# Self-attention and the context's key/value projection as one stage

### Which function is being tuned?

```python
def _L0_attn_ref(h):                       # self-attention, 32 heads of 16, 8 key/value heads
    qkv = (h @ w_qkv.T + b_qkv).reshape(B, S, 8, 4 + 2, 16)
    q, k, v = qkv[:, :, :, :4], qkv[:, :, :, 4], qkv[:, :, :, 5]
    q, k = _rope(q, cos, sin), _rope(k, cos, sin)      # k, v repeated 4 times
    scores = where(causal, einsum('bqhd,bkhd->bhqk', q, k) / 16, finfo.min)
    return softmax(scores) @ v @ w_dense.T + b_dense
def _L0_xattn_ref(h, ctx):                 # cross-attention, 32 heads of 128, 8 key/value heads
    q, k, v = h @ Wq, ctx @ Wk, ctx @ Wv   # 512 -> 4096, 1024, 1024
    q, k = rope(q, pos), rope(k, pos)
    return softmax(where(mask == 0, -1e9, q @ k.T / sqrt(128))) @ v @ Wo
x = x + _L0_attn_ref(_layernorm(x))
x = x + _L0_xattn_ref(_layernorm(x), ctx)
x = x + _L0_ffn_ref(_layernorm(x))
```

### Which lines change?

`self_attention` and `cross_keys_values` become one function, `self_attention_and_keys_values`. In each of its four turns, 16 projections of the context (8 of keys, 8 of values) are placed between the 16 softmax units; the weights Wk and Wv are loaded and split again in every turn, in 16 pieces. Self-attention's keys are projected once for all eight key/value heads and spread to the layout that the heads need by DMAs through DRAM, so that a turn has five projections of queries and keys instead of eight. Head masks are applied when the query is split, on 64 partitions per pair of heads; the causal mask is added in PSUM by a matmul; the maximum is taken from PSUM. The tables cosx and sinx are kept in DRAM scratch during the stage, and read back at its end.

```diff
-        self_attention(nc, at, io, locals())
-        cross_keys_values(nc, at, io, locals())
+        self_attention_and_keys_values(nc, at, io, locals())
...
-        psQ, psS, psP, psO = ps[0:2], ps[2:4], ps[4:6], ps[6:8]
+        psQ, psS, psP, psO = ps[0:3], ps[3:5], ps[5], ps[6:8]
...
-        PROJ = (10, 11, 11, 13, 14, 15, 17, 18)
+        PROJ = (-5, -4, 0, 4, 8)
+        SPREAD = (-2, -1, 3, 7)
+        CT = (4, 4, 5, 5)
+        KEY = (6, 7, 9, 10, 13, 15, 18, 19)
+        VALUE = (5, 6, 7, 9, 13, 14, 15, 17)
+        SPLIT = (2, 2, 3, 3, 3, 4, 7, 8, 10, 10, 11, 11, 11, 12, 14, 16)
...
+            unit("softmax", 0)
+            unit("turn", 1)
+            put("krope", KEY, 1)
+            unit("pv", 2)
             unit("norm", 4, 8, 2)
...
+            put("w", SPLIT)
+            put("ct", CT)
+            put("ck", KEY)
+            put("cs", (4,))
+            put("v", (V,))
+            put("v32", (V32,))
+            put("proj", PROJ)
...
+                if kind == "spread":                                   # sync engine
+                    if n == 0:
+                        sp.dma_start(rscr[:, :], kc[:, :]).then_inc(s_kd.sem, 16)
+                        sp.wait_ge(s_kd.sem, s_kd.at(i, 0))
...
+                            sp.dma_start(dst[o:o + 32, :], src).then_inc(s_ka[n % 2].sem, 16)
...
                 if kind == "score":                                    # TensorE
+                    nc.tensor.matmul(psS[g][:, :], m["ident_b"][:, :], cm, start=True, stop=False)
...
-                                last = split3(nc, psS[n % 2][:, COL(t, hp, b):COL(t, hp, b) + S],
-                                              qm_h[:, q:q + P], qm_l[:, q:q + P],
-                                              r16["ka_h"][:, kk:kk + S], r16["ka_l"][:, kk:kk + S], True, True)
+                                last = split3(nc, psS[g][:, COL(t, hp, b):COL(t, hp, b) + S],
+                                              qm_h[rows, q:q + P], qm_l[rows, q:q + P],
+                                              ka[rows, kk:kk + S], ka[rows, kk + GT:kk + GT + S],
+                                              False, (t, hp, b) == (1, 1, 1))
                 if kind == "turn":
                     pe.wait_ge(s_exp.sem, s_exp.at(i, n))
-                    pe.wait_ge(s_pl.sem, s_pl.back(i, n, 2))
+                    pe.wait_ge(s_pl.sem, s_pl.back(i, n, 1))
...
                 if kind == "softmax":                                  # ScalarE
-                    nc.scalar.activation(pr[:, o:o + 512], pr[:, o:o + 512], ACT.Exp, scale=SCALE_SELF).then_inc(s_exp.sem, 1)
+                    if n % 2 == 0:
+                        for c in range(8):
+                            last = nc.scalar.activation(pr[:, o + c * S:o + (c + 1) * S], psS[0][:, c * S:(c + 1) * S],
+                                                        ACT.Exp, bias=mx[:, c:c + 1])
+                    else:
+                        act.wait_ge(s_sub.sem, s_sub.at(i, n // 2))
+                        nc.scalar.activation(pr[:, o:o + 512], pr[:, o:o + 512], ACT.Exp).then_inc(s_exp.sem, 1)
...
+                if kind == "w":                                        # GpSimd
+                    nc.gpsimd.tensor_tensor(lo, raw_of(n), hi.bitcast(F32), ALU.subtract).then_inc(w_lo.sem, 1)
...
-                if kind == "mask":                                     # VectorE
-                    mask_heads(lambda dst, src, h: nc.vector.tensor_scalar(dst, src, h, None, ALU.mult), "qa_h", qm_h, n
-                               ).then_inc(s_qmh.sem, 1)
+                if kind == "rope_lo" and n > 0:
+                    for h in range(HPG):
+                        last = nc.vector.scalar_tensor_tensor(head(qm_l, j, h), batches(t1[:, o:o + GT]),
+                                                              m["hmask"][:, h:h + 1], head(qm_h, j, h),
+                                                              ALU.mult, ALU.subtract)
```

More of the change, by code:

```diff
@@ L211, in build @@
             for k2 in range(2):
-                chunks.append((tabv[:, 2 * k2:2 * k2 + 2, :], (2, 256), tab_h[:, k2 * 512:k2 * 512 + 512],
-                               tab_l[:, k2 * 512:k2 * 512 + 512]))
+                tabs = [w[:, k2 * 512:k2 * 512 + 512].rearrange("p (k n) -> p k n", k=2) for w in (tab_h, tab_l)]
+                chunks.append((tabv[:, 2 * k2:2 * k2 + 2, :], (2, 256), *tabs))
+            wqkv = io["w_qkv"].rearrange("(k p) n -> p k n", p=P)
             for k in range(KT):
[L215 to L220, removed]
+                chunks.append((wqkv[:, k, 0:512], None, wqk_h[:, k * 640:k * 640 + 512], wqk_l[:, k * 640:k * 640 + 512]))
+            keys = [w[:, :].rearrange("p (k n) -> p k n", n=640)[:, :, 512:640] for w in (wqk_h, wqk_l)]
+            chunks.append((wqkv[:, :, 512:640], (KT, P), *keys))
+            chunks.append((wqkv[:, :, 640:768], (KT, P), *(w[:, :].rearrange("p (k n) -> p k n", k=KT) for w in (wv_h, wv_l))))
             for k in range(KT):
@@ new lines, in self_attention_and_keys_values @@
+    cosx, sinx, kscr, vscr, cscr, rscr = (m[n] for n in ("cosx", "sinx", "kscr", "vscr", "cscr", "rscr"))
+    LOW, HIGH = m["LOW"], m["HIGH"]
+    xt_h, xt_l = at("xta_h", LOW, [KT * GT], F32R), at("xta_l", LOW + 8, [KT * GT], F32R)
+    on = at("ona", LOW + 16, [GROUP * D], F32)
+    ct_h, ct_l = at("cta_h", LOW + 24, [KT * P], F32R), at("cta_l", LOW + 26, [KT * P], F32R)
+    qm_h, qm_l = at("qm_h", LOW + 28, [2 * 2048], F16), at("qm_l", LOW + 36, [2 * 2048], F16)
+    ka = at("ka", LOW + 44, [2 * 2 * GT], F16)
@@ L407, in unit, with put @@
                         steps.append((kind, n, ahead))
-            unit("norm", 4, 8, 2)
[L410 to L416, removed]
-            unit("score", -1)
[L418 to L425, removed]
-            unit("dense", 16, 4)
[L427 to L430, removed]
+            def put(kind, places, lag=0, only=None):
+                for n, place in enumerate(places):
+                    for ahead in range(2):
+                        if place + lag == s - ahead * UNITS and only in (None, n):
+                            steps.append((kind, n, ahead))
+            unit("softmax", 0)
+            unit("turn", 1)
+            put("krope", KEY, 1)
+            unit("pv", 2)
+            unit("norm", 4, 8, 2)
+            put("v_turn", (V_TURN,))
+            unit("score", -1)
+            put("rope", PROJ, 1)
+            put("rope_lo", PROJ, 2)
+            put("spread", SPREAD)
+            put("cv", VALUE)
+            for n in range(4):
+                put("lnT", LN_T, only=n)
+                put("ln", LN, only=n + 1)
+                put("ln_lo", LN_T, only=n)
+            unit("y", 17, 4)
+            unit("dense", 16, 4)
+            put("ln", LN, only=0)
+            put("w", SPLIT)
[5 more added lines that the diff above has]
+            put("proj", PROJ)
+        USES = ("lnT", "v", "v_turn", "proj", "dense", "y", "ct", "ck", "cv")
+        uses = [x for x in steps if x[0] in USES]
+        assert len(uses) % 3 == 0 and all(ahead == 1 for _, _, ahead in uses[-3:])
         def turn_steps(i):
@@ L438, in readers, with program @@
         def readers(kind, n):
-            return {"lnT": (s_xl, n), "v": (s_v32, n), "v_turn": (s_vl, n), "proj": (s_t1, n), "dense": (s_cl, n), "y": (s_xr, n)}[kind]
+            return {"lnT": (s_xl, n), "v": (s_v32, n), "v_turn": (s_vl, n), "proj": (s_t1, n), "dense": (s_cl, n),
+                    "y": (s_xr, n), "ct": (x_cl, n), "ck": (k_t1, n), "cv": (v_s, n)}[kind]
         class Products:
             def __init__(self, i):
-                self.turn = i
-                self.uses = [x for x in turn_steps(i) if x[0] in ("lnT", "v", "v_turn", "proj", "dense", "y")]
+                self.turn, self.run = i, turn_steps(i)
             def __getitem__(self, use):
-                return psQ[self.uses.index(use) % 2]
+                return psQ[uses.index(use) % 3]
             def last_reads(self, use):
[L452 to L455, removed]
-                    return [(signal.sem, signal.at(self.turn + ahead, event))]
-                return [(s_t1.sem, s_t1.at(self.turn + 1, -1)), (s_cl.sem, s_cl.at(self.turn, -1)),
-                        (s_xr.sem, s_xr.at(self.turn, -1))]
-        def program(eng, step):
+                n, turn = uses.index(use) - 3, self.turn
+                while n >= 0 and uses[n] not in self.run:
+                    n -= 3
+                if n < 0:
+                    n, turn = max(k for k in range(len(uses)) if k % 3 == n % 3), turn - 1
+                kind, event, ahead = uses[n]
+                signal, event = readers(kind, event)
+                return signal.sem, signal.at(turn + ahead, event)
+        def program(eng, step, before_last=lambda: None):
             def turn(i):
@@ L477, in turned, with tile_of, head, batches @@
             return bank[:, :].rearrange("p (c d) -> p c d", d=HD_SELF)
-        COL = lambda t, hp, b: ((t * 2 + hp) * 2 + b) * S
```

(222 more changed lines are left out.)

509 lines of the change are left out of this document (174 added, 335 removed).

### What does the profiler show before the change?

The page is one execution under the profiler, slowest core; times in us unless marked ns, Lnnn a source line. Parts: engine busy times, 40 slices in busy tenths (PEclk is TensorE's granted clock), DMA queues, the critical chain, the costliest instruction groups (busy, mean ns, idle before and its releaser), DMA issues. The chain is left out here.

```text
span 2122.5 us, 36664 instructions
## 1 busy us (share of the span) xinstructions
PE 1833.2 (86%) x12128; PEld 1372.0 (65%) x12128; DVE 1435.3 (68%) x2299; ACT 1135.7 (54%) x2779; POOL 688.5 (32%) x606
## 2 busy tenths in 40 slices
PE   3767676866799959999999999999999968999998
PEld 2556565655677747777777777777777744555555
DVE  6698887968544555556656566665566657878776
ACT  2556464645444436555556555565555536666664
POOL 0444343432022212222222222222222204666665
PEclk9768787875899979999999999999999979999999
DMA  6000000000432221111102011110110021111102
GB/s 201 1 2 1 2 1 1 2 1 2 139 116 105 89 87 40 31 40 40 40 10 62 17 44 35 40 40 30 40 40 20 11 80 31 41 50 40 40 0 80
DMA packets 80907, 89.56 MB, mean 42 GB/s; under 512 B 10800, under 2 KB 55984, under 8 KB 80688
## 3 DMA queue, kind: packets, MB, share of 16 engines
q1 hardware_dynamic: 75824, 86.85, 12.8%
q10 hardware_dynamic: 4992, 1.49, 0.3%
HBM read 67.34 MB, written 20.97 MB: 42 GB/s over the span
## 5 line engine op out<-in xcount | busy, mean ns | idle before, releaser
L1356 POOL TENSOR_TENSOR swx<-swx,sinx 128x512 f32<-128x512 f32 x128 | 165.7, 1295 | 276.2 <-ACT swx L1307 276.2
L114 PE MATMUL psX<-wo_h,ot_h 128*128 128x512 f32 x512 | 209.3, 409 | 38.1 <-DVE x_res L1417 38.1
L1324 ACT ACTIVATE pr_x<-psX,mx_x 128x64 f32<-128x64 f32 x512 | 152.7, 330 | 136.9 <-DVE mx_x L1397 136.6
L114 PE MATMUL psX<-xtx_h,wq_h 128*128 128x512 f32 x512 | 214.1, 418 | 3.9 <-issue 3.9
L1362 POOL TENSOR_TENSOR pr_x<-pr_x,rinv_x 128x512 f32<-128x512 f32 x64 | 66.9, 1046 | 455.8 <-DVE rinv_x L1403 455.8
L1315 ACT ACTIVATE q_h<-t1x 128x512 f16<-128x512 f32 x128 | 80.8, 631 | 238.0 <-DVE t1x L1385 238.0
L115 PE MATMUL psX<-xtx_l,wq_h 128*128 128x512 f32 x512 | 201.9, 394 | 0.0
L116 PE MATMUL psX<-xtx_h,wq_l 128*128 128x512 f32 x512 | 201.8, 394 | 0.0
L115 PE MATMUL psX<-wo_l,ot_h 128*128 128x512 f32 x512 | 200.3, 391 | 0.0
L116 PE MATMUL psX<-wo_h,ot_l 128*128 128x512 f32 x512 | 200.0, 391 | 0.0
L1591 PE MATMUL psF<-xtf_h,wgu 128*128 128x512 f16 x448 | 173.8, 388 | 7.2 <-issue 2.8
(11 more groups left out here) (201 smaller groups left out, 5248.1 us busy)
## 6 DMA issues: line engine op xcount, KB each, us to landing
v_scratch<-v_out SPq DMA_DIRECT2D x32, 256.0 KB, 2.2
k_scratch<-k_out SPq DMA_DIRECT2D x32, 256.0 KB, 2.5
stage_x<-in_wq SPq DMA_DIRECT2D x32, 256.0 KB, 2.7
k_x<-k_scratch SPq DMA_DIRECT2D x32, 256.0 KB, 3.3
v_x<-v_scratch SPq DMA_DIRECT2D x32, 256.0 KB, 3.4
stage_x<-in_wo SPq DMA_DIRECT2D x32, 256.0 KB, 2.8
x_res<-in_x SPq DMA_DIRECT2D x4, 1024.0 KB, 13.8
ctx_in<-in_ctx SPq DMA_DIRECT2D x16, 256.0 KB, 3.8
```

Of the source, the lines that this page charges most:

```text
L114: nc.tensor.matmul(out, wh, xh, start=first, stop=False)
L1324: last = nc.scalar.activation(pr[:, o:o + S], psS[n][:, c * S:(c + 1) * S], ACT.Exp, bias=mx[:, n * 8 + c:n * 8 + c + 1], accum_out=sums[: ...
L1356: nc.gpsimd.tensor_tensor(sw[:, o:o + GT], sw[:, o:o + GT], sinx[:, c:c + GT], ALU.mult).then_inc(s_t2.sem, 1)
```

### How fast was the old version?

| | before |
|---|---|
| median of 3 runs | 2124.41 us (2123.61 to 2124.62) |
| the profiled execution's own time | 2124.25 us |
| its span | 2122.5 us |
| TensorE (PE) busy | 1833.2 us, 86% |
| VectorE (DVE) busy | 1435.3 us, 68% |
| ScalarE (ACT) busy | 1135.7 us, 54% |
| GpSimd (POOL) busy | 688.5 us, 32% |
| mean granted TensorE clock | 0.922 of full speed |

### What was expected?

TensorE was taken as the limit: 126 us a turn, about 110 at a higher clock, 130 with waits, against 169. Four turns save about 156 us, about 35 are given back, net about 125 of 2124: 2000 us, range 1935 to 2065.

### What happened to the run time?

Run time went up by 9.4%.

The changed kernel took 2325.9 us (median of 4 runs, 2321.5 to 2328.3) against 2124.5 us before (2123.6 to 2126.8): ratio 1.0944, interval 1.0923 to 1.0965. It is 201 us slower, where 2000 us had been predicted.

The account below looks back on a forecast made before the run.

Parts of the forecast that it names:

- The forecast of busy time per turn of 512 tokens: Merged turn: VectorE 75 us, ScalarE 92, GpSimd 51, TensorE 126 at the old clock.
- The head masking: Self-attention: the change removes 39.6 us of masking on VectorE, its costliest work, and 27.1 us on ScalarE.
- the forecast's 46 us of key and value products: TensorE in a merged turn: 46 us added in the sum 85 - 8 + 3 + 46 = 126 us.
- with some waits in the softmax chain I take 130 us a turn: Merged stage: TensorE becomes the limit, and a turn takes 130 us with some waits, against 169 for both stages before.
- a fuller TensorE would hold a higher clock: TensorE in a merged turn: about 110 us instead of 126 if the fuller engine holds a higher clock.
- the extra splits: Merged stage: weight splitting is added in every turn, listed without a size of its own.
- The strongest way to the other side: Merged stage: in-order queues make every unit wait for a round trip; turn about 175 us, 2160 us; slower 0.06.
- the forecast's 21 us a turn: ScalarE: 64 added exponentials of 64 columns a turn at 0.33 us, about 21 us against 5 for the whole-row form.

### Why was the prediction wrong?

**The outcome and its main cause.** The changed kernel took 2325.9 us against 2124.5. The main cause is the place of one short VectorE step in the new order: TensorE's value product waited 260 us in 31 places for the normalisation of the previous pair of units, which was queued behind the next unit's softmax. With the normalisation put at the head of its step, 111 us of that wait were left and the kernel took 2221.2 us; with it one step earlier, and nothing else changed, the wait fell to 2.3 us and the time to 2171.7 us: 154 of the 201 us lost. That is less than the 258 us of wait removed: TensorE met other waits afterwards, so that its idle time in the stage fell by 127 us, and a further 25 us came off its busy time, as the granted clock rose from 0.76 to 0.82.

**Right: the work.** The forecast of busy time per turn of 512 tokens held within some 10%: VectorE 77 us measured (75 forecast), ScalarE 85 (92), GpSimd 53 (51), TensorE 139 (126 at the old clock). The head masking did go, 39.6 us of VectorE and 27.1 us of ScalarE per turn, and TensorE was the busiest engine by far. Most of its 13 us too many can be explained by an estimate: the forecast's 46 us of key and value products had been read where the granted clock was 0.96, and at the merged stage's 0.77 they would be about 57.

**Wrong: "with some waits in the softmax chain I take 130 us a turn".** This step failed. It took the largest busy sum, 126 us or 110 at a higher clock, and so left 4 to 20 us for waits. A turn lasted 220 us, of which TensorE idled 81, and 69.5 of these were the wait for the normalisation. Busy sums bound a turn from below; they say nothing of where an in-order queue stands still. The order of the steps could be read before the run: the normalisation had moved from the head of a step to behind the next unit's maximum and transposed split, while TensorE's value product stayed at the head of the same step. Between the two stands a chain over the DMA queue, ScalarE and VectorE: in one instance, a load of weights that landed late, its split, four quarter copies (2.39 us together), eight exponentials (1.75 us together), the split of the transposed probabilities, and then 0.8 us of normalisation, while TensorE stood 10.8 us.

**Wrong: the clock.** The forecast hoped that a fuller TensorE would hold a higher clock and need 110 us. It was idler, and got less: a granted clock of 0.76 of 2.4 GHz in the stage, a mix of the two levels 1.2 and 2.4, against 0.82 in the same part before. As the waits went, it rose again with the same 4848 TensorE instructions: to 0.79 with the normalisation at the head of its step, and to 0.82 with it one step earlier. TensorE's idle time in these three was 341, 232 and 214 us and its busy time 557, 562 and 532 us, so that the higher clock showed in the busy time only at the second step. The Trainium skill, "TensorE: Matmul & The Clock Gate", section "What's actually happening", says that the clock is granted by how busy the engine has been; these stretches agree in direction.

**Not priced: the streamed weights.** The forecast counted the extra splits as busy time only; the loads that they wait for in every turn had no term. With 62 of 64 loads left out, and the splits kept, the time fell by 40, 43 and 37 us in three orders of the same stage (as changed, with the normalisation first in its step, and one step earlier). In the changed kernel ScalarE waited 38 us for pieces of Wk, with its reads of projections and its exponentials behind them: by the code a load starts only when GpSimd has finished with the piece two before, in the same one of two buffers.

**Not priced: rotated queries at the head of ScalarE's list.** With the normalisation one step earlier, ScalarE stood 64 us in 15 waits for a sum made by GpSimd, with other work behind it. Splitting the queries later in the same step cut this wait to 6.9 us and gave 40 us.

**The strongest way to the other side** was named in the prediction with the right mechanism, in-order queues that interleave projections with the softmax chain, but at the wrong place and size. It put the round trip at the single bank for transposed probabilities and a turn at 175 us. That bank cost 15 us of waiting in the whole stage; the value product's banks, no fewer than before but freed late, cost 260. Once these were freed in time, the single bank's wait became the longest of TensorE's list, 48 us in 23 places, so the rival held a part of the truth; its share of the time was not measured.

**Merging was not the loss as such.** With the normalisation one step earlier and the queries split later, the merged kernel took 2131.5 us, 0.4% above the kernel before. No run had the merged stage faster than the two stages apart, so that the merge can gain at all is not shown. What stays open is the remaining 131 us to the forecast of 2000. About 40 us are loads, if they cost in this order what they cost in the other three; the rest lies in many waits of TensorE, the longest for the single bank of transposed probabilities (41 us in 20 waits) and for layer norms (30 us), and was not taken apart.

### What carries over to other kernels?

When two streams are merged into in-order queues, sums of busy time give only a floor: follow, for each buffer that an engine reuses, where the step that frees it stands in its own engine's list, and what has to drain ahead of it. A short step that frees a bank belongs right behind the product it reads, with a whole step of slack, and not behind the next unit's chain. A read of something that arrives from outside (a load, another engine's sum) goes behind the work that is ready, or it holds that work too.

### What did the runs show of the hardware?

Copies on ScalarE from 32 partitions took as long as from 64: 589 ns for 32 x 512 in the changed kernel, 595 ns for 64 x 512 before, so that four quarter moves took 2.39 us in the timeline where two half moves take 1.2. The rows of the changed kernel (300 to 520 us) and of the kernel before (200 to 320 us):

```profile
L759 ACT ACTIVATE swa<-psA 32x512 f32<-32x512 f32 x20 | 11.8, 589 | 18.2 <-PE psA L116 18.0
```

```profile
L599 ACT ACTIVATE swa<-psA 64x512 f32<-64x512 f32 x8 | 4.8, 595 | 11.9 <-PE psA L116 11.9
```

Eight exponentials of 64 columns each last about 0.33 us in the record, but a run of eight took 1.75 us, 0.22 us apiece: the forecast's 21 us a turn for them was too high by half (15.5 us for 71 of them).
